# A fused adaLN block on one core: residual updates and modulated features kept in PSUM, the second LayerNorm applied on ScalarE

### What does this kernel compute?

```python
h = _layernorm(x) * (1 + ca) + sa
x = x + ga * attention(h)        # 16 heads, 4 key/value heads, 2 pooled + 128 local keys
h = _layernorm(x) * (1 + cb) + sb
# ffn: top-4 of 128 experts by softmax(h @ w_router); every expert is a mix of 8 basis functions
probs = softmax(h @ w_router); topk_p, topk_idx = top_k(probs, 4)
basis = silu(h @ w_gate) * (h @ w_up)          # T x 8 x 128
mixed = sum over the 4 experts of coeff * (mix[topk_idx] . basis)
x = x + gb * (mixed @ w_down + shared_ffn(h))
```

### Which lines change?

Six things change.

- The modulated features (`hf`, `hf2`) and the gated updates (`upd`, `updf`) are written back in place to the PSUM bank they come from, instead of to SBUF; what overwrites those banks on TensorE now waits for the low part (`h_lo`, `f_lo`), not only for the features.
- The second LayerNorm is applied by ScalarE (`f_normed`), with a scale 1/std and a bias -mean/std. GpSimd computes that bias in two further operations of `ln2`.
- `f_normed(m1)` stands on ScalarE between `exps(b, 1)` and `exps(b, 2)`; `f_normed(m2)` between `split_out(b, 0)` and `split_probs(b, 1, 0)`.
- `f_norm`, now statistics alone, moves up in VectorE's list for both tiles. GpSimd's list keeps its order.
- The copy of the router logits moves from VectorE to ScalarE, into `f_route`, and waits for VectorE's top-8.
- `f_down` on TensorE waits for that copy instead of for the top-8.

```diff
-        hf2 = stage[1][:, 768:1024].rearrange("p (h n) -> p h n", h=2)
+        hf2 = ps[:, FM, 0:D].rearrange("p (h n) -> p h n", h=2)
...
-            def ln2(n):
+            def ln2(n, u):
                 gp.wait_ge(S["f_var"], n + 1)
-                gp.tensor_tensor(veps[:], mv[:, 1:2], leps[:], ALU.add).then_inc(S["f_veps"], 1)
+                gp.tensor_tensor(mneg[:], mv[u][:, 0:1], minus1[:], ALU.mult)
+                gp.tensor_tensor(veps[:], mv[u][:, 1:2], leps[:], ALU.add).then_inc(S["f_veps"], 1)
                 gp.wait_ge(S["f_veps"], n + 1)
-                gp.tensor_tensor(rs2[:], veps[:], mhalf[:, 0:1], ALU.pow).then_inc(S["f_rs"], 1)
+                gp.tensor_tensor(rs2[:, u:u + 1], veps[:], mhalf[:, 0:1], ALU.pow).then_inc(S["f_rs"], 1)
+                gp.wait_ge(S["f_rs"], n + 1)
+                gp.tensor_tensor(nmr[:, u:u + 1], mneg[:], rs2[:, u:u + 1], ALU.mult).then_inc(S["f_nmr"], 1)
...  # TensorE
             def probs_T(b, t, s, more=True):
-                        pe.wait_ge(S["hf_ready"], b + 2)
+                        pe.wait_ge(S["h_lo"], b + 2)
             def f_inner_T(n, u):
                 if real(n + 2):
-                    pe.wait_ge(S["f_hf"], n + 3)
+                    pe.wait_ge(S["f_lo"], n + 3)
             def f_down(n):
                 if real(n + 2):
-                    pe.wait_ge(S["top_ready"], n + 3)
+                    pe.wait_ge(S["lg_ready"], n + 3)
...  # ScalarE
+            def f_normed(n, u):
+                act.wait_ge(S["f_nmr"], n + 1)
+                act.activation(xh2, x[:, n, :], ACT.Identity, bias=nmr[:, u:u + 1], scale=rs2[:, u:u + 1]
+                               ).then_inc(S["f_xh"], 1)
             def f_route(n):
+                act.wait_ge(S["top_ready"], n + 1)
+                act.copy(lg[:], ps[:, FM, 256:384]).then_inc(S["lg_ready"], 1)
                 act.wait_ge(S["nm_ready"], n + 1)
+                act.wait_ge(S["lg_ready"], n + 1)
...  # ScalarE, body
                     exps(b, 1)
+                if real(m1):
+                    f_normed(m1, 0)
+                if back:
                     exps(b, 2)
...
                     split_out(b, 0)
+                if real(m2):
+                    f_normed(m2, 1)
+                if back:
                     split_probs(b, 1, 0)
...  # VectorE
-                ve.tensor_tensor(upd[:, 0, :], ps[:, AO, 0:D], gate_a[:], ALU.mult).then_inc(S["upd_ready"], 1)
+                ve.tensor_tensor(ps[:, AO, 0:D], ps[:, AO, 0:D], gate_a[:], ALU.mult).then_inc(S["upd_ready"], 1)
...
             def f_norm(n, f, u):
+                ve.bn_stats(bst[:], x[:, n, :]).then_inc(S["f_bn"], 1)
+                if u == 0:
+                    ve.wait_ge(S["f_bn"], n + 1)
                     ve.tensor_scalar(mod_f[:], modT[:, f, 4:8], 1.0, None, ALU.mult)
-                ve.bn_stats(bst[:], x[:, n, :]).then_inc(S["f_bn"], 1)
-                carrier(S["f_bn"], n + 1)
-                ve.bn_aggr(mv[:], bst[:]).then_inc(S["f_var"], 1)
-                ve.wait_ge(S["f_rs"], n + 1)
-                ve.wait_ge(S["f_var"], n + 1)
-                ve.tensor_scalar(xh2, x[:, n, :], mv[:, 0:1], rs2[:, 0:1], ALU.subtract, ALU.mult
-                                 ).then_inc(S["f_xh"], 1)
+                else:
+                    carrier(S["f_bn"], n + 1)
+                ve.bn_aggr(mv[u][:], bst[:]).then_inc(S["f_var"], 1)
             def f_top4(n):
-                ve.wait_ge(S["l_ps"], n + 1)
-                ve.tensor_copy(lg[:], ps[:, FM, 256:384]).then_inc(S["lg_ready"], 1)
+                carrier(S["l_ps"], n + 1)
                 ve.max(top8[:], ps[:, FM, 256:384]).then_inc(S["top_ready"], 1)
...
-                ve.tensor_tensor(updf[:], ps[:, FM, 0:D], gate_f[:], ALU.mult).then_inc(S["updf_ready"], 1)
+                ve.tensor_tensor(ps[:, FM, 0:D], ps[:, FM, 0:D], gate_f[:], ALU.mult).then_inc(S["updf_ready"], 1)
...  # VectorE, body: f_norm(m1) from behind maxima(b, 2) to ahead of normed(b + 1);
     # f_norm(m2) from behind split_probs(b, 1, 0) to ahead of rotate_k(b + 1)
```

More of the change, by code:

```diff
@@ L112, in build @@
         xh = sb("xh", [P, D])
-        hf = sb("hf", [P, 2, P])
         hh = sb("hh", [P, 2, P], F32R)
@@ L148, in build @@
         leps = sb("leps", [P, 1])
-        mv = sb("mv", [P, 2])
+        mv2 = sb("mv", [P, 2, 2])
+        mv = [mv2[:, u] for u in range(2)]
         veps = sb("veps", [P, 1])
-        rs2 = sb("rs2", [P, 1])
+        rs2 = sb("rs2", [P, 2])
+        nmr = sb("nmr", [P, 2])
+        mneg = sb("mneg", [P, 1])
+        minus1 = sb("minus1", [P, 1])
         fh2, fl2 = sb("fh", [P, 2, 2, P], F32R), sb("fl", [P, 2, 2, P], F32R)
@@ L218, in build @@
         q_rot kT_ps qT_ps kpz kT_hi kT_lo qT_hi qT_lo s_ps nmax_ready exp_done rinv_ready p_ready pT_ps
-        pT_hi pT_lo o_ps oT_hi_r oT_lo_r pp_ps ppT_ready y_ps upd_ready x_mid f_bn f_var f_veps f_rs f_xh
+        pT_hi pT_lo o_ps oT_hi_r oT_lo_r pp_ps ppT_ready y_ps upd_ready x_mid f_bn f_var f_veps f_rs f_nmr f_xh
         f_hT_ps f_hf f_hi f_lo l_ps lg_ready top_ready nm_ready take_ready rest_ready ex_ready coef_ready
@@ L402, in _ @@
             gp.memset(leps[:], LN_EPS)
+            gp.memset(minus1[:], -1.0)
             gp.memset(mhalf[:], -0.5).then_inc(S["const_done"], 1)
@@ L477, in body @@
                 if real(m1):
-                    ln2(m1)
+                    ln2(m1, 0)
                 if back:
@@ L489, in body @@
                 if real(m2):
-                    ln2(m2)
+                    ln2(m2, 1)
                 if real(m0):
@@ L971, in hidden @@
                 for h in range(2):
-                    ins = act.activation(hf[:, h, :], ps[:, A3, P * h:P * h + P], ACT.Identity,
+                    ins = act.activation(ps[:, A3, P * h:P * h + P], ps[:, A3, P * h:P * h + P], ACT.Identity,
                                          bias=mod_a[:, 2 + h:3 + h], scale=mod_a[:, h:h + 1])
@@ L975, in hidden @@
                 act.wait_ge(S["hf_ready"], b + 1)
-                act.copy(hh[:], hf[:]).then_inc(S["h_hi"], 1)
+                act.copy(hh[:], ps[:, A3, 0:D].rearrange("p (h n) -> p h n", h=2)).then_inc(S["h_hi"], 1)
             def semantic_k(b):
@@ L1030, in f_hidden @@
                 for h in range(2):
-                    ins = act.activation(hf2[:, h, :], ps[:, FM, P * h:P * h + P], ACT.Identity,
+                    ins = act.activation(ps[:, FM, P * h:P * h + P], ps[:, FM, P * h:P * h + P], ACT.Identity,
                                          bias=mod_f[:, 2 + h:3 + h], scale=mod_f[:, h:h + 1])
@@ L1404, in split_h @@
                 ve.wait_ge(S["h_hi"], b + 1)
-                ve.tensor_tensor(hl[:], hf[:], hh[:].bitcast(F32), ALU.subtract).then_inc(S["h_lo"], 1)
+                ve.tensor_tensor(hl[:], ps[:, A3, 0:D].rearrange("p (h n) -> p h n", h=2), hh[:].bitcast(F32),
+                                 ALU.subtract).then_inc(S["h_lo"], 1)
             def rotate_k(b):
@@ L1467, in add_attention @@
                 ve.wait_ge(S["y_ps"], b + 1)
-                ve.tensor_tensor(upd[:, 0, :], ps[:, AO, 0:D], gate_a[:], ALU.mult).then_inc(S["upd_ready"], 1)
+                ve.tensor_tensor(ps[:, AO, 0:D], ps[:, AO, 0:D], gate_a[:], ALU.mult).then_inc(S["upd_ready"], 1)
                 ve.wait_ge(S["upd_ready"], b + 1)
-                ve.tensor_tensor(x[:, 2 * b + 1, :], x[:, 2 * b + 1, :], upd[:, 0, :], ALU.add
+                ve.tensor_tensor(x[:, 2 * b + 1, :], x[:, 2 * b + 1, :], ps[:, AO, 0:D], ALU.add
                                  ).then_inc(S["x_mid"], 1)
@@ L1497, in f_top4 @@
                 ve.wait_ge(S["take_ready"], n + 1)
+                ve.wait_ge(S["lg_ready"], n + 1)
                 ve.tensor_scalar(nm[:], top8[:, 0:1], -1.0, None, ALU.mult).then_inc(S["nm_ready"], 1)
@@ L1552, in f_add @@
                     ve.wait_ge(S["gate_f_ld"], 16 * f + 16)
-                ve.tensor_tensor(updf[:], ps[:, FM, 0:D], gate_f[:], ALU.mult).then_inc(S["updf_ready"], 1)
+                ve.tensor_tensor(ps[:, FM, 0:D], ps[:, FM, 0:D], gate_f[:], ALU.mult).then_inc(S["updf_ready"], 1)
                 ve.wait_ge(S["updf_ready"], n + 1)
-                ve.tensor_tensor(x[:, n, :], x[:, n, :], updf[:], ALU.add).then_inc(S["x_done"], 1)
+                ve.tensor_tensor(x[:, n, :], x[:, n, :], ps[:, FM, 0:D], ALU.add).then_inc(S["x_done"], 1)
             def body(b, back, front):
@@ L1566, in body @@
                     z_max()
+                if real(m1):
+                    f_norm(m1, b - 1, 0)
                 if front:
@@ L1579, in body @@
                     maxima(b, 2)
-                if real(m1):
-                    f_norm(m1, b - 1, 0)
-                if back:
                     maxima(b, 3)
@@ L1621, in body @@
                     f_chunk(m1, 0, 0)
+                if real(m2):
+                    f_norm(m2, b - 1, 1)
                 if front:
@@ L1629, in body @@
                     split_probs(b, 1, 0)
-                if real(m2):
```

(1 more changed line is left out.)

### Where does the old version spend its time?

How to read it: one execution, slowest core, us unless ns; L and a number is a source line. 1 busy time by engine, 2 the same in 40 slices (tenths; PEclk the granted TensorE clock), 3 DMA queues, 4 the chain that set the end, 5 groups by cost and what they waited for, 6 DMA issues and landing times.

```text
span 793.6 us, 14397 instructions
## 1 busy us (share of the span) xinstructions
PE 686.8 (87%) x4020; PEld 567.8 (72%) x4020; DVE 642.4 (81%) x1914; ACT 357.2 (45%) x1214; POOL 246.9 (31%) x327
## 2 busy tenths in 40 slices
PE   3165975879999999999999999999999999998986
PEld 0065763667787777777787878787877777787765
DVE  5899557457888888888888888888888888888774
ACT  1122123544646464646464646464646464645331
POOL 1666011122333333333333232323232323233222
PEclk9655686989999999999999999999999999999998
DMA  7442000110000000000000000000000000000001
GB/s 236 156 119 95 1 0 1 34 34 0 17 18 18 17 18 18 17 18 17 19 15 20 15 20 15 20 15 20 17 17 21 14 21 14 21 16 21 14 8 26
DMA packets 23316, 23.83 MB, mean 30 GB/s; under 512 B 2736, under 2 KB 20928, under 8 KB 23232
## 3 DMA queue, kind: packets, MB, share of 16 engines
q1 hardware_dynamic: 23296, 23.59, 9.9%
HBM read 18.78 MB, written 4.80 MB: 30 GB/s over the span
## 4 chain that ended last, share of the span: by engine, by line
PE 61%; DVE 18%; issue 9%; ACT 6%; POOL 2%; DMA 1%; DVEq 1%; SPq 0%; POOLq 0%; ACTq 0%
PE ps L513 18%; PE ps L515 16%; PE ps L514 16%; DVE pT_l L1452 2%; PE ps L682 2%; ACT probs L1010 2%; DMA both<-in_L_wmod_dram 1%; DVE nmax L1442 1%; PE ps L544 1%; PE ps L704 1%; PE ps L666 1%; ACT hf L972 1%; POOL rs L455 1%; PE ps L760 1%; DVE prod L1539 1%
## 5 line engine op out<-in xcount | busy, mean ns | idle before, releaser
L513 PE MATMUL ps<-wgu_h,fh 128*128 128x512 f32 x320 | 134.9, 421 | 0.3 <-DVE shared L1530 0.3
L515 PE MATMUL ps<-wgu_h,fl 128*128 128x512 f32 x320 | 127.3, 398 | 0.0
L514 PE MATMUL ps<-wgu_l,fh 128*128 128x512 f32 x320 | 126.9, 397 | 0.0
L1010 ACT ACTIVATE probs<-ps,nmax 128x130 f32<-128x130 f32 x256 | 90.7, 369 | 52.6 <-DVE nmax L1442 52.6
L1047 ACT ACTIVATE both<-ps 128x256 f32<-128x256 f32 x160 | 59.1, 379 | 69.0 <-PE ps L515 69.0
L1539 DVE SCALAR_TENSOR_TENSOR prod<-both,w,ps 128x128 f32<-128x128 f32 x256 | 77.5, 344 | 9.9
L466 POOL TENSOR_TENSOR both<-both,prod 128x256 f32<-128x256 f32 x64 | 47.1, 736 | 107.3 <-DVE prod L1539 107.3
L1526 DVE SCALAR_TENSOR_TENSOR both<-both,ps 128x256 f32<-128x256 f32 x160 | 66.0, 412 | 7.8 <-ACT both L1047 5.2
L515 PEld LDWEIGHTS ps<-wgu_h,fl 128*128 128x128 f32 x320 | 60.8, 190 | 14.0
L513 PEld LDWEIGHTS ps<-wgu_h,fh 128*128 128x128 f32 x320 | 61.1, 191 | 9.7 <-DVE prod L1539 0.6
L514 PEld LDWEIGHTS ps<-wgu_l,fh 128*128 128x128 f32 x320 | 61.3, 192 | 8.0
(11 more groups left out here) (272 smaller groups left out, 2026.9 us busy)
## 6 DMA issues: line engine op xcount, KB each, us to landing
x<-in_L_attn_x_dram SPq DMA_DIRECT2D x4, 1024.0 KB, 7.8
out_dram<-x SPq DMA_DIRECT2D x32, 128.0 KB, 1.7
gate_a<-gates SPq DMA_DIRECT2D x16, 128.0 KB, 2.9
gate_f<-gates SPq DMA_DIRECT2D x16, 128.0 KB, 3.1
both<-in_L_wmod_dram SPq DMA_DIRECT2D x3, 512.0 KB, 7.2
both<-in_L_attn_Wo_dram SPq DMA_DIRECT2D x4, 256.0 KB, 3.8
both<-in_L_ffn_w_gate_dram SPq DMA_DIRECT2D x2, 512.0 KB, 3.7
both<-in_L_ffn_w_up_dram SPq DMA_DIRECT2D x2, 512.0 KB, 3.8
```

The lines of the kernel that those rows point to most:

```text
L513: pe.matmul(out_, lh, rh, start=start, stop=False, **kw)
L514: pe.matmul(out_, lh, rl, start=False, stop=False, **kw)
L515: return pe.matmul(out_, ll, rh, start=False, stop=stop, **kw)
L1010: ins = act.activation(probs[:, h, :], ps[:, A0 + g % 3, NK * s:NK * s + NK], ACT.Exp, bias=nmax[:, h:h + 1], accum_out=psums[:, h:h + 1])
```

### How long did it take before?

| what | value |
|---|---|
| median time | 796.37 us |
| lowest time | 792.91 us |
| span of the profiled execution | 793.6 us |
| TensorE, VectorE, ScalarE, GpSimd busy, share of the span | 87%, 81%, 45%, 31% |
| 420 to 500 us: TensorE, VectorE, ScalarE, GpSimd busy of 80 us | 76.61, 69.58, 41.58, 26.81 us |
| granted TensorE clock, 180 to 660 us / last 53 us | 1.00 / 0.93 |
| VectorE low part of a 128x512 tile (L1452), mean | 683 ns |
| ScalarE pass over 128x256 (L1047), mean | 379 ns |
| VectorE `f_split`, the tile at 405.14 us / at 426.85 us | 1.83 / 0.42 us |

### What happened to the run time?

The edit cost 11.2% of the run time.

The changed kernel takes 884.34 us (median of 4 runs, 882.27 to 885.78) against 796.11 us: a ratio of 1.112, 95% interval [1.110, 1.115]. It is 88 us slower. Of the four executions of the kernel before, one took 1676.08 us and is left out of the ratio; the 796.37 us of the table is the median without the last of the four.

The account below looks back on a forecast made before the run. TensorE was taken to bound the steady part. Per iteration 3.6 + 0.7 + 1.2 - 1.2 = 4.3 us, over 14 iterations 60 us, less a few in the tail: 796 + 57 = 853 us, range 822 to 876.

Parts of the forecast that it names:

- The long wait: TensorE's transposes of probabilities start late because ScalarE's split_probs(b,1,0) stands behind GpSimd's bias for m2: 3.6 us lost per iteration.
- The clock: TensorE's granted clock was 1.00; one that falls with the idle time would add to the time, no size given.
- The small new waits: On TensorE per iteration: f_down waits for ScalarE's logits copy, 0.7 us; f_inner_T for the low part, 0.8 (m1) and 0.4 (m2).
- What was to be gained: TensorE's waits for mT_l (0.9 us) and pT_l (0.3): at most about 1.2 us of 39.5 come back per iteration.
- The way to the other side: GpSimd's bias is ready before ScalarE gets there, so only the 1.2 us count: 779 us; faster given 0.06.

### Why was the prediction right in direction and too small in size?

**The main cause.** ScalarE now waits for GpSimd's bias of the second LayerNorm in front of a rounding of probabilities that TensorE needs next. Each engine runs its list in order, so the rounding starts some 3.8 us late (3.2 of waiting and the pass itself), and TensorE, which has nothing else in its list before the transposes of the next probabilities, stands still for 3.47 us in each full iteration; behind eleven of 13 such waits its clock falls to half for some 3 to 5.5 us of work. With only that ScalarE line moved four operations later, behind the next rounding too, the kernel took 818.1 us instead of 884.3: 66 of the 88 us. With the wait kept but filled with unused matmuls it took 859.8 us at a clock of 1.00: so 24.5 us of the 66 are the clock and, by difference, the other 42 the standing still. The 22 us that the move does not give back come with the small waits below: without the long wait one iteration still took 41.1 us instead of 39.5.

**The long wait: right.** It was forecast as 3.6 us per iteration, from the durations of the chain (GpSimd's rotations, a sum, the variance, power and product, then ScalarE's pass, the rounding and the low part). The trace shows 3.47.

**The clock: the step that failed.** The sum took every microsecond of waiting at its own length and left the clock at 1.00; that it could fall stood in the text as a remark without a price. Per iteration the waits come to 3.47 + 1.06 (twice `f_inner_T`) + 0.59 (`f_down`) + 0.20 (scores) - 1.19 (the waits of 0.90 for `mT_l` and 0.29 for `pT_l`, which went) = 4.1 us, almost the forecast 4.3. But one iteration grew from 39.5 to 46.1 us, by 6.6 (460.8 us for the ten from 318.51 to 779.32 us). The trace also prices the difference by itself: in two of the 13 iterations with a 3.5 us wait the clock did not fall. One of these, from the transposes behind the wait to the next `f_inner_T`, and one where it fell:

```profile
274.43 0.66 PE L689 MATMUL ps<-tab,probs 128*128 128x128 f32 x4 [3.47 <-DVE pT_l L1474]
...
279.45 0.30 PE L736 MATMUL ps<-tab,both 128*128 128x128 f32 x1 [0.47 <-DVE fl L1510]
...
365.06 1.12 PE L689 MATMUL ps<-tab,probs 128*128 128x128 f32 x4 [3.49 <-DVE pT_l L1474]
...
371.66 0.30 PE L736 MATMUL ps<-tab,both 128*128 128x128 f32 x1 [0.49 <-DVE fl L1510]
```

At a clock of 1.00 this work took 5.02 us; in the other eleven iterations it took 6.6 or 7.5 (as from 410.73 to 418.23 us). Five times 1.6 and six times 2.5 us make 23 us, near the 24.5 that the filler gave back. The two iterations whose clock held took 44.1 us each, 4.6 more than the 39.5 of before: so the waits were priced nearly right, and the other 2.0 us per iteration are the clock. With 23 us more, the forecast of 853 would have been 876, still 8 us short.

**The small new waits: right in sign, hidden in the result.** `f_inner_T`, waiting for the low part instead of the features, was put at 1.2 us per iteration and measured 1.06; `f_down`, behind the copied logits, at 0.7 and measured 0.59. Their true price shows only where the long wait is absent: with the LayerNorm left on VectorE, the PSUM part and the logits copy alone cost 33 us. The waits for the low part alone came to 0.65 + 1.5 us per iteration there, and behind five of 13 waits of 1.5 us the clock fell too, which cost 8 of the 33 us. So this part, too, is a loss by itself, though it takes the most work off VectorE (44 of the 57 us).

**What was to be gained: right, and small.** The forecast put the most that could come back at 1.2 us per iteration, since TensorE was busy 76.6 of 80 us. Both waits did go: the one for `mT_l` with the PSUM part (with the LayerNorm alone moved it stayed), the one for `pT_l` with the LayerNorm (with that left on VectorE it stayed). VectorE's low part of the features (`f_split`) took 1.83 us beside a GpSimd operation and 0.42 us elsewhere; reading PSUM its mean fell from 1152 to 424 ns, and that of the sum of `updf` into `x` from 1232 to 422. GpSimd had not moved away. In the kernel before, `f_split` at 405.14 us ran beside the product of `probs` and `rinv` (404.79 us, 1.90 us long); in the changed kernel it still does:

```profile
437.86 1.90 POOL L452 TENSOR_TENSOR probs<-probs,rinv 128x1024 f32<-128x1024 f32 x1
438.16 0.42 DVE L1510 TENSOR_TENSOR fl<-ps,fh 128x256 fp32r<-128x256 f32 x1
```

The Trainium skill ("SBUF — State Buffer", section "Who interferes with whom") says that a VectorE instruction with two SBUF inputs contends with a GpSimd instruction that reads SBUF; these means, with one input moved to PSUM, agree. But VectorE was not what bounded the kernel, so 57 us of its work bought TensorE 1.2 us per iteration.

**The way to the other side.** The strongest case for a faster kernel was that GpSimd's bias is ready before ScalarE gets there. It was not: the bias was written at 408.75 us, and ScalarE had been free since 405.66.

**Left open.** What made the clock hold in two iterations out of thirteen with the same wait was not tried, nor what made it fall behind five of 13 waits of 1.5 us in the kernel with the LayerNorm left on VectorE. Of the 6.6 us per iteration some 0.5 is neither in the 4.1 of the waits nor in the 2.0 of the clock. It may be how a wait is counted: matmuls of 512 columns start 0.23 us apart and are shown 0.40 us long, so a wait that is counted from the shown end costs 0.17 us more than its number, and there are three waits more per iteration than before.

### What carries over to other kernels?

Before moving a short operation to an idle engine, look at what that engine does next: on an in-order list the operation brings its own wait along, and everything behind it is as late as its slowest input. The place in the list matters more than the 0.6 us that the operation takes; here a move by four operations was worth 66 us. A new wait on a TensorE that ran almost without gaps must be priced with the slower clock that may follow it (here 2.0 us per iteration on 4.6 of waiting), and moving work off an engine that isn't the bound is worth only the waits that this engine imposed on the one that is.

### What was not expected of the hardware?

The clock fell to the 1.2 GHz level on a TensorE that was waiting only some 6 us of each 46, and behind a wait of 2.7 us too (the first of them: its four transposes at 187.39 us took 1.11 us). With the LayerNorm left on VectorE it fell behind waits of 1.5 us, though only behind five of 13. With waits of up to 1.2 us, as many as six in an iteration, it stayed at 1.00 (the kernel with the ScalarE line moved). Sixteen float32 passes of 224 columns on constants, 3.19 us of work thrown away per iteration, held it at 1.00 and made the changed kernel 24.5 us faster.
